# Moving one of the 128 row gathers of each batch from GpSimd to SyncE as single-row transfers

## The diff under test

The 16th gather of head 3 is no longer made by GpSimd. VectorE signals when the row numbers of head 3 are written. SyncE writes that column of 128 numbers to DRAM and reads it back as one row on one partition, loads 32 numbers at a time into registers, and issues one 1 KB transfer for each token into a buffer of its own (`single3`). In SyncE's order this stands behind the store of the output tile and ahead of the next turn's routed weights. TensorE waits for the four groups of 32 rows before the last pair of products of head 3, and reads the new buffer there. The counts of finished gathers that other engines wait for are adapted (`gathered`).

```diff
--- before.py
+++ after.py
@@ -1,3 +1,5 @@
+import itertools
+
 import concourse.bass as bass
 from concourse import mybir
 from contextlib import ExitStack
@@ -35,6 +37,7 @@
 
 HEADS, TOP, KEYS, RING, HALF = 8, 16, 128, 32, 8
 MHA_HEADS, HID, EXP0, EXP2 = 8, 2 * D, 4, 8
+ROW_HEADS, ROW_GROUP = (3,), 32
 HOPS, DOUBLE_HOPS = 4 * HEADS, (25, 27, 29, 31)
 GATED_FIRST, EARLY_STATES = 1, 20
 
@@ -178,6 +181,7 @@
         segment_first = nc.dram_tensor("segment_first", (EDGES, FCH), F32).ap()
         node_table = nc.dram_tensor("node_table", (NODES, NCH), F32).ap()
         running = nc.dram_tensor("running", (EDGES, NCH), F32).ap()
+        row_list = nc.dram_tensor("row_list", (P, 1), I32).ap()
         carried_nodes = nc.dram_tensor("carried_nodes", (NODES, NCH), F32).ap()
 
         edge = ExitStack()
@@ -1221,6 +1225,8 @@
             return [sb(n, shape, dt, c) for n in names.split()]
 
         routed = sb("routed", [P, 4, HID + 1], F32, c)
+        row_index = sb("row_index", [1, P], I32, c)
+        single = {h: sb(f"single{h}", [P, 2 * D], F32, c) for h in ROW_HEADS}
         x, z, zn, zT, xo, x_cur, zH, zH_next, adjT = tiles("x z zn zT xo x_cur zH zH_next adjT", [P, D])
         stats, mv = sb("stats", [P, 6], F32, c), sb("mv", [P, 2], F32, c)
         std, rstd, row_sum, row_std, row_scale = tiles("std rstd row_sum row_std row_scale", [P, 1])
@@ -1272,6 +1278,15 @@
                  "carried_in gate_in gate_out var16 std16 gated")
         S = {n: sem("l_" + n, c) for n in names.split()}
         rows_in = [sem(f"rows_in{j}", c) for j in range(4)]
+        single_in = {h: [sem(f"single_in{h}_{j}", c) for j in range(P // ROW_GROUP)] for h in ROW_HEADS}
+        single_chosen, index_out, index_back = (
+            {h: sem(f"{n}{h}", c) for h in ROW_HEADS} for n in ("single_chosen", "index_out", "index_back"))
+        row_list = m["row_list"]
+        assert max(ROW_HEADS) < HEADS // 2
+
+        def gathered(j, batch, half):
+            each, first = (2 * TOP - 1, TOP - 1) if j in ROW_HEADS else (2 * TOP, TOP)
+            return 16 * (each * batch + first + TOP * half)
         block = c.enter_context(nc.Block())
 
         def attends(batch, h):
@@ -1321,6 +1336,28 @@
             sp.wait_ge(m["carried_scattered"], 16)
             sp.dma_start(gate_carried, m["carried_nodes"].rearrange("(p n) c -> p n c", p=P))\
                 .then_inc(S["carried_in"], 16)
+            serial = itertools.count()
+
+            def single_rows(batch, h):
+                column = h * TOP + TOP - 1
+                sp.wait_ge(single_chosen[h], batch + 1)
+                sp.dma_start(row_list, index_next[:, column:column + 1]).then_inc(index_out[h], 16)
+                sp.wait_ge(index_out[h], 16 * (batch + 1))
+                sp.dma_start(row_index[:, :], row_list.rearrange("p o -> o p")).then_inc(index_back[h], 16)
+                sp.wait_ge(index_back[h], 16 * (batch + 1))
+                wait(sp, S["diag_used"], 2 * (HEADS * (batch - 1) + h) + 2)
+                sp.nop(nofuse=True)
+                for j in range(P // ROW_GROUP):
+                    places = [sp.alloc_register(f"place{next(serial)}") for _ in range(ROW_GROUP)]
+                    sp.load(places, row_index[0:1, j * ROW_GROUP:(j + 1) * ROW_GROUP])
+                    for r in range(ROW_GROUP):
+                        p = j * ROW_GROUP + r
+                        place = sp.snap(places[r], donate=True, min_val=0, max_val=HEADS * KEYS * KEYS - 1)
+                        sp.dma_start(single[h][p:p + 1, :], io["memory"][bass.ds(place, 1), :])\
+                            .then_inc(single_in[h][j], 16)
+                    for place in places:
+                        sp.free_register(place)
+
             experts = io["route_wr"].rearrange("(l e k p) c -> e p l k c", l=2, e=17, k=2)
 
             def body(b, front, choice, back):
@@ -1336,6 +1373,9 @@
                         .then_inc(S["adj_in"], 16)
                 if back and attends(b - 2, 0):
                     store(b - 3)
+                if choice:
+                    for h in ROW_HEADS:
+                        single_rows(b - 1, h)
 
             def store(batch):
                 wait(sp, S["out_tile"], batch + 1)
@@ -1360,7 +1400,7 @@
                         if h % 4 == 0:
                             wait(pool, S["index_copied"], 2 * (b - 2) + h // 4 + 1)
                             pool.nop(nofuse=True)
-                        for k in range(TOP):
+                        for k in range(TOP - (h in ROW_HEADS)):
                             if k % HALF == 0:
                                 wait(pool, S["diag_used"], 2 * (n - 2) + k // HALF + 1)
                                 pool.nop(nofuse=True)
@@ -1516,12 +1556,16 @@
                 for layer in (mha, routed_ffn, gcn, gated_experts, gin, similarities):
                     yield from layer(b)
 
-            def gathered_products(n, h, k0):
+            def gathered_products(batch, n, h, k0):
 
                 for k in range(k0, k0 + 4):
                     if k % HALF == 0:
                         wait(pe, S["diag2_ready" if k else "diag_ready"], n + 1)
                     row = ring[:, (h % 2) * TOP + k, :]
+                    if h in ROW_HEADS and k == TOP - 1:
+                        for arrived in single_in[h]:
+                            wait(pe, arrived, 16 * ROW_GROUP * (batch + 1))
+                        row = single[h]
                     d = diag[:, k // HALF, (k % HALF) * P:(k % HALF + 1) * P]
                     pe.matmul(kT_ps[:, 0:D], row[:, 0:D], d, start=(k == 0), stop=(k == TOP - 1))
                     last = pe.matmul(v_ps[:, 0:D], d, row[:, D:2 * D], start=(k == 0), stop=(k == TOP - 1))
@@ -1556,9 +1600,9 @@
                         .then_inc(S["q_made"], 1)
                 if weigh:
                     if q == 0:
-                        pe.wait_ge(rows_in[h % 4], 16 * TOP * (2 * batch + h // 4 + 1))
+                        pe.wait_ge(rows_in[h % 4], gathered(h % 4, batch, h // 4))
                         wait(pe, S["kv_ready"], n)
-                    gathered_products(n, h, 4 * q)
+                    gathered_products(batch, n, h, 4 * q)
                     if q == 3:
                         pe.nop(nofuse=True)
                         wait(pe, S["diag_used"], 2 * n + 2)
@@ -2041,7 +2085,7 @@
             def copy_index(batch, half):
 
                 for j in range(4):
-                    wait(dve, rows_in[j], 16 * TOP * (2 * batch - 1 + half))
+                    wait(dve, rows_in[j], gathered(j, batch - 1, half))
                 cols = slice(half * 4 * TOP, (half + 1) * 4 * TOP)
                 plain()
                 dve.tensor_copy(index[:, cols], index_next[:, cols]).then_inc(S["index_copied"], 1)
@@ -2093,10 +2137,16 @@
                     cols = slice(2 * j * TOP, 2 * (j + 1) * TOP)
                     link(dve.scalar_tensor_tensor(found[:, 1, :, :], found[:, 1, :, :], float(KEYS),
                                                   found[:, 0, :, :], ALU.mult, ALU.add))
+                    for row_head in ROW_HEADS:
+                        if row_head // 2 == j:
+                            wait(dve, index_out[row_head], 16 * batch)
                     own.do(dve.tensor_tensor(two(index_next[:, cols]), found[:, 1, :, :], two(head_base[:, cols]),
                                              ALU.add))
                     wait(dve, S["soft_out"], 4 * batch + j + 1)
                     link(dve.tensor_reduce(soft_sum[:, :], soft[:, :, :], AX.X, ALU.add))
+                    for row_head in ROW_HEADS:
+                        if row_head // 2 == j:
+                            dve.sem_inc(single_chosen[row_head], 1)
                     link(dve.reciprocal(soft_sum[:, :], soft_sum[:, :]))
                     link(dve.tensor_tensor(two(mem_w_next[:, cols]), soft[:, :, :],
                                            soft_sum[:, :].unsqueeze(2).to_broadcast([P, 2, TOP]), ALU.mult))
```

## The computation

```python
def _L3_ffn_ref(x, Wq_pk, pk_keys, Wq, keys_table, values_table, Wo):
    b, n, d = x.shape                                  # n = 128 tokens, d = 128
    q = (x @ Wq).reshape(b, n, HEADS, DIM) * DIM ** (-0.5)
    kv_scores, indices = _pk(x, Wq_pk, pk_keys)        # top 16 of 128 x 128 pairs, softmax
    offsets = jnp.arange(HEADS) * NUM_KV               # NUM_KV = 16384
    ind = indices + offsets[None, None, :, None]
    k = jnp.einsum('bnhk,bnhkd->bnhd', kv_scores, keys_table[ind])
    v = jnp.einsum('bnhk,bnhkd->bnhd', kv_scores, values_table[ind])
    sim = jnp.einsum('bihd,bjhd->bhij', q, k)
    ...
    return out @ Wo                                    # added to x
```

## Where the time went without the edit

| what | value |
|---|---|
| median of three runs | 13,975.56 us (13,974.77 to 13,976.17) |
| profiled execution, its own time | 13,929.33 us |
| profiled execution, span | 13,927.5 us |
| GpSimd (POOL) busy | 10,063.9 us, 72% of the span |
| TensorE (PE) busy | 9,255.5 us, 66% |
| VectorE (DVE) busy | 8,608.6 us, 62% |
| ScalarE (ACT) busy | 5,542.5 us, 40% |
| ring gathers on GpSimd (L1367) | 8,192, 954 ns each, 7,815.6 us busy |
| mean granted TensorE clock | 0.821 of full speed |

### Its profile

The page is one execution under the profiler, slowest core; times in us unless marked ns, Lnnn a source line. Parts: engine busy times, 40 slices in busy tenths (PEclk is TensorE's granted clock), DMA queues, the critical chain, the costliest instruction groups (busy, mean ns, idle before and its releaser), DMA issues.

```text
span 13927.5 us, 237533 instructions
## 1 busy us (share of the span) xinstructions
PE 9255.5 (66%) x66479; PEld 8202.0 (59%) x66479; DVE 8608.6 (62%) x34439; ACT 5542.5 (40%) x15103; POOL 10063.9 (72%) x10520
## 2 busy tenths in 40 slices
PE   2566520001777777777887787787777787777785
PEld 1455520001577777777776777777767777777775
DVE  9666643334666666666666666666666666666663
ACT  0233300001444544444444444444444444444442
POOL 0677777775577777777777777777777777777777
PEclk9777755555788888888888888888888888888887
DMA  5000012221233333333333333333333333333333
GB/s 213 10 7 6 6 36 23 23 23 20 74 109 111 109 110 110 109 109 111 109 110 109 110 109 109 111 109 110 109 109 109 110 109 109 109 109 109 111 108 100
DMA packets 584717, 1256.44 MB, mean 90 GB/s; under 512 B 207145, under 2 KB 309050, under 8 KB 574652
## 3 DMA queue, kind: packets, MB, share of 16 engines
q0 software_dynamic: 466976, 1089.02, 29.1%
q1 hardware_dynamic: 107132, 140.66, 2.9%
q10 hardware_dynamic: 9504, 12.98, 0.3%
HBM read 1153.16 MB, written 88.80 MB: 89 GB/s over the span
## 4 chain that ended last, share of the span: by engine, by line
POOL 25%; PE 19%; issue 14%; DVE 11%; ACT 3%; DMA 3%; DVEq 0%; POOLq 0%; ACTq 0%; PEldq 0%
POOL ring L1367 25%; PE kT_ps L1526 5%; PE v_ps L1527 5%; DMA ring<-in_memory,index 3%; DVE diag L2111 1%; PE wide L1391 1%; PE wide L1400 1%; PE wide L1383 1%; ACT diag L1730 1%; PE wide L1507 1%; PE wide L1417 1%; DVE vals_i L2037 1%; DVE rest L2036 1%; PE wide L1418 1%; PE wide L1419 1%
## 5 line engine op out<-in xcount | busy, mean ns | idle before, releaser
L1367 POOL DMA_INDIRECT ring<-in_memory,index x8192 | 7815.6, 954 | 2669.9 <-issue 2415.3
L1526 PE MATMUL kT_ps<-diag,ring 128*128 128x128 f32 x16384 | 3699.2, 313 | 692.1 <-DMA ring<-in_memory,index 682.0
L1527 PE MATMUL v_ps<-ring,diag 128*128 128x128 f32 x16384 | 3631.5, 308 | 0.0
L1526 PEld LDWEIGHTS kT_ps<-diag,ring 128*128 128x128 f32 x16384 | 2954.4, 225 | 795.9 <-issue 662.8
L1527 PEld LDWEIGHTS v_ps<-ring,diag 128*128 128x128 f32 x16384 | 2948.7, 225 | 0.0
L842 POOL DMA_INDIRECT sorted_src<-moved,place x1120 | 1113.6, 994 | 704.0 <-DVE place L754 377.8
L931 POOL DMA_INDIRECT rows<-node_table,index x1056 | 998.1, 945 | 341.4 <-issue 331.7
L1730 ACT ACTIVATE diag<-ident,mem_w 128x128 f32<-128x128 f32 x4096 | 1244.6, 386 | 0.0
L2111 DVE TENSOR_SCALAR diag<-ident,mem_w 128x128 f32<-128x128 f32 x4096 | 876.1, 303 | 199.0 <-PE v_ps L1527 157.6
L1011 PE MATMUL ends_ps<-ident,ends 128*32 128x128 f32 x3 | 0.8, 411 | 1401.3 <-DVEq L1167 1401.3
L1011 PEld LDWEIGHTS ends_ps<-ident,ends 128*32 128x32 f32 x3 | 0.3, 120 | 1401.7 <-DVEq L1167 1401.6
(11 more groups left out here) (470 smaller groups left out, 20428.7 us busy)
## 6 DMA issues: line engine op xcount, KB each, us to landing
ring<-in_memory,index POOLq DMA_INDIRECT x8192
running<-zero_row SPq DMA_DIRECT2D x48, 1024.0 KB, 26.3
routed<-in_route_wr SPq DMA_DIRECT2D x128, 257.0 KB
sorted_src<-moved,place POOLq DMA_INDIRECT x1120, 2.1
rows<-node_table,index POOLq DMA_INDIRECT x1056, 2.9
segment_first<-zero_row SPq DMA_DIRECT2D x16, 1024.0 KB, 17.9
running<-state ACTq DMA_DIRECT2D x66, 192.0 KB, 2.2
adjT<-in_adjT SPq DMA_DIRECT2D x128, 64.0 KB, 1.9
```

The source lines that it names most:

```text
L1367: pool.indirect_dma_start(out=ring[:, (h % 2) * TOP + k, :], out_offset=None, in_=io["memory"], in_offset=bass.IndirectOffsetOnAxis(ap=ind ...
L1526: pe.matmul(kT_ps[:, 0:D], row[:, 0:D], d, start=(k == 0), stop=(k == TOP - 1))
L1527: last = pe.matmul(v_ps[:, 0:D], d, row[:, D:2 * D], start=(k == 0), stop=(k == TOP - 1))
```

## Timing with the edit

The kernel now needs 0.54% less time.

| | before | after |
|---|---|---|
| median | 13,975.17 us (13,972.78 to 13,976.17) | 13,897.33 us (13,894.82 to 13,899.91) |
| ratio | | 0.9946, 95% interval 0.9933 to 0.9959 |
| profiled execution, its own time | 13,929.33 us | 13,895.46 us |
| profiled execution, span | 13,927.5 us | 13,893.7 us |

The timed runs fell by 77.8 us. The two spans are only 33.8 us apart, less than half of that; the first pair of experiments looks into it.

The account below looks back on a forecast made before the run. The prediction took GpSimd's back-to-back gathers, 128 at 1.25 us a turn, to bound the long loop. One fewer in each of 64 turns saves 80 us: 13,975.6 - 80 = 13,896 us, range 13,875 to 13,975 us.

Parts of the forecast that it names:

- 64 x 1.25 = 80 us: GpSimd in the long loop: one gather of 1.25 us fewer in each of 64 turns, all on the pacing path.
- The estimate of 0.5 us a row: SyncE's issue of the 128 row transfers: about 0.5 us a row, 64 us a turn.
- the two small transfers: SyncE, each turn: two small transfers in a row besides the 128 row transfers, with no time given for them.
- a smaller risk: GpSimd's gathers might run longer beside many little transfers: a smaller loss, no size or separate chance given.
- 0.89 us each: SyncE's rows ahead of the adjacency load: 114 / 128 = 0.89 us a row allowed before anything is late.
- the forecast's own numbers: Adjacency load on SyncE: issued at 9242.33 in the kernel before, wanted at about hop 7, near 9290.
- The risk named: SyncE rows of 1.0 us or more: adjacency load 14 us late every turn, near 14,850 us; slower by over 0.2%: 0.20.
- TensorE's 35 us of waits for rows in four turns: TensorE waits about 35 us for gathered rows in four turns, so it could follow a slightly quicker GpSimd.
- the sum: Whole kernel: 13,975.6 - 80 = 13,896 us, range 13,875 to 13,975 us; chance of faster by over 0.2%: 0.70.

Follow-up runs that it names:

- the first pair of experiments: The kernel before and the changed kernel, both without edit, profiled in one set on one chip: 13,942.12 us (span 13,940.4) and 13,860.98 us (span 13,859.2).

## Review

### Why the prediction was right

**What sets the time.** The main cause of the 78 us is that GpSimd issued 128 gathers in a turn back to back, one in 1.25 us, and makes 127 now. In one set of runs the gathers' stretch of the loop shrank from 10,323.8 to 10,249.0 us, 74.8 of the 81 us by which the kernel's span fell. With the gather left out and nothing in its place the kernel took 77.3 us less (13,864.5 beside 13,941.8), about what the change gives, and neither VectorE's signal nor TensorE's four new waits show in it. The forecast had 64 x 1.25 = 80 us, and so 13,896 us; 13,897.3 was measured.

**What SyncE's rows cost.** Nothing that shows. With GpSimd keeping its gather and SyncE fetching the rows as well, the kernel took 13,943.6 us beside 13,941.8 (ratio 0.9992 to 1.0011). The estimate of 0.5 us a row was good: 128 took 59.9 us, 0.47 each. The forecast put nothing for the two small transfers that bring the row numbers into one row, though they take about 10 us of waiting in a turn. With one head that cost nothing, because they were done before the buffer was free: SyncE still waited 385 us in 60 turns, 6.4 us each, for TensorE to free it. That GpSimd's gathers would run longer beside many little transfers, named as a smaller risk, did not happen: 956 ns beside 955. The Trainium skill, page "DMA: Bandwidth & Descriptors", section "SWDGE vs HWDGE vs iDMA", says that GpSimd builds its descriptors in software while hardware makes those of SyncE's transfers; the equal gather time agrees with two issuers that do not share that work.

**The limit on SyncE.** The forecast said that the rows stand ahead of the adjacency load and may take up to 0.89 us each, 114 us together, and that beyond this the load would come late in every turn and the kernel get slower. With one head's rows, 60 us, the load kept its place in the turn and was first read 50.6 us after it was issued; the forecast's own numbers (issued at 9,242, wanted near 9,290) had 48. With two heads on SyncE the rows and the round trips of their numbers took SyncE about 150 us, TensorE waited 983 us for the load in 9,600 us, and the kernel took 14,877 us, 952 more than before. The risk named was real, by the mechanism named; one head was on the safe side of it. The figure of 0.89 us a row itself was not tried; the two runs only place the limit between one head's rows and two heads'.

**The room behind GpSimd.** This step was argued from the wrong figure. The forecast took TensorE's 35 us of waits for rows in four turns, 8.8 us a turn, as its room to follow a quicker GpSimd. With eight gathers left out in a turn instead of one, which is 10 us less on GpSimd, the kernel took 13,827.7 us beside 13,925.4: 98 us less (81 to 128 by the interval of the ratio), 1.5 us a turn (1.3 to 2.0). The room was about 1.5 us and not 8.8. TensorE's waits for rows did vanish (515 to 8 us), but GpSimd waited 640 us for TensorE, and waits of TensorE for VectorE and ScalarE grew in their place. The 1.25 us that the change takes just fits into this room; so the sum was right with little to spare, and by this figure a second gather would bring next to nothing, which no run tried by itself. That the change stayed inside the room was in part luck: nothing in the forecast told 1.5 from 8.8.

**The spans that did not fit.** The first profiled executions spanned 13,927.5 and 13,893.7 us, 34 apart instead of 78. Profiled in one set, the same two kernels spanned 13,940.4 and 13,859.2 us. The kernel before ran in 13,975, 13,942 and 13,925 us in three sets, and its first profiled execution (13,929.3 us) lies 43 us below the fastest timed run of its own set (13,972.8), while that of the changed kernel is one of its four timed runs. So the 34 us mixed the change with a difference of that kind. The difference is not of the loop alone: in the first pair of profiles the first gather of the loop started 15.8 us later in the changed kernel, behind a part that the change does not touch. The second and third set ran on different chips; for the first the chip is not known. Whether the chip is what makes the sets differ was not tried.

### What to carry to other kernels

When one engine issues back to back and the others wait for it, an instruction taken off it is worth its whole interval, but only as far as the next chain lies behind. The waits of the other engines do not measure that distance: leaving out several of the bounding instructions at once does, and here it showed about 1.5 us a turn where the waits promised 8.8. An idle queue that takes over the work needs its limit worked out from what stands behind it in program order, not from its free time: SyncE had room for 60 us of rows and not for 120 with their round trips, though a turn is 160 us long. And when two kernels are only some tenths of a per cent apart, their spans are to be compared within one set of runs: here the same kernel differed by 0.36% between sets.

### What the runs showed of the hardware

A transfer of one 1 KB row with its address from a register took SyncE 0.47 us to issue (59.9 us for 128, four loads of 32 registers included), and the second 128 of a turn went at the same rate (59.7 us). One indirect transfer of 128 such rows took GpSimd 0.95 us, and 1.25 us from start to start.

Turning 128 row numbers from a column into a row by way of DRAM is slow beside their 512 bytes. In the kernel after, SyncE waited 435.7 us in 61 waits for the write, 7.1 us each, and 178.7 us in 60 waits for the read back, 3.0 us each. With one head this lies in free time. With two heads, the time from the issue of the column's write to the first row transfer is 13.9 and 13.6 us in one turn (9184.86 to 9198.75 and 9258.68 to 9272.32), 27.5 of the 152 us of the loop that sets the turn.

The time of an unchanged kernel differed by 0.36% between sets of runs (13,975.2 to 13,925.4 us), while within a set most of its runs lay within 0.05% of the median.
